# Ratio attention: q in pieces of 512 positions, k in two fixed halves, eight loop bodies written out

**Profiler page.** The page is one execution under the profiler, slowest core; times in us unless marked ns, Lnnn a source line. Parts: engine busy times, 40 slices in busy tenths (PEclk is TensorE's granted clock), DMA queues, the critical chain, the costliest instruction groups (busy, mean ns, idle before and its releaser), DMA issues. The chain is left out here.

```text
span 5028.9 us, 103187 instructions
## 1 busy us (share of the span) xinstructions
PE 4738.2 (94%) x24954; PEld 1990.0 (40%) x24954; DVE 3796.7 (75%) x5638; ACT 3475.0 (69%) x4607; POOL 3173.3 (63%) x2078
## 2 busy tenths in 40 slices
PE   7689999999999999999999999679999898999899
PEld 4323333333333333333333333237677345777544
DVE  7778888888888888888888888656766235676433
ACT  5578888888888888888888888435555223555432
POOL 5779999999999999999999999422221102222110
PEclk9889999999999999999999999889999999999999
DMA  4532022022012102202202200320000000000000
GB/s 143 158 43 30 6 30 31 5 31 30 13 24 31 24 12 30 31 5 31 30 6 30 31 5 6 106 74 4 4 4 2 17 0 25 4 4 4 1 13 21
DMA packets 104103, 138.73 MB, mean 28 GB/s; under 512 B 41432, under 2 KB 77440, under 8 KB 97920
## 3 DMA queue, kind: packets, MB, share of 16 engines
q1 hardware_dynamic: 104064, 138.26, 13.5%
HBM read 92.05 MB, written 46.14 MB: 27 GB/s over the span
## 5 line engine op out<-in xcount | busy, mean ns | idle before, releaser
L672 POOL TENSOR_TENSOR y<-y 128x1024 f32<-128x1024 f32 x1408 | 2653.1, 1895 | 286.2 <-ACT y L758 262.1
L794 DVE TENSOR_TENSOR wt<-ps_n,y 128x512 f32<-128x512 f32 x4096 | 2541.9, 682 | 353.7 <-PE ps_n L696 311.6
L758 ACT ACTIVATE y<-ps_d 128x1024 f32<-128x1024 f32 x2048 | 2014.1, 1021 | 377.5 <-PE ps_d L690 372.2
L696 PE MATMUL ps_n<-qr,kr 96*128 x4096 | 1397.1, 382 | 0.0
L690 PE MATMUL ps_d<-qf,kf 96*128 (+1 forms) x4102 | 1224.5, 380 | 0.4 <-ACT y L758 0.4
L703 PE MATMUL ps_o<-wt,v_pair 128*32 128x512 f32 x8200 | 1092.5, 605 | 5.6 <-POOL v_pair L679 2.2
L696 PEld LDWEIGHTS ps_n<-qr,kr 96*128 x4096 | 395.5, 97 | 1295.7 <-issue 1045.9
L766 ACT ACTIVATE y<-y 128x1024 f32<-128x1024 f32 x640 | 673.2, 1052 | 0.0
L690 PEld LDWEIGHTS ps_d<-qf,kf 96*128 (+1 forms) x4102 | 399.8, 98 | 377.7 <-issue 50.2
L1280 ACT ACTIVATE wa_pr<-wa_sm,wa_mn 128x256 f32<-128x256 f32 x512 | 254.2, 498 | 324.3 <-DVE wa_mn L1363 324.3
L1107 POOL TENSOR_TENSOR wa_u<-wa_u,wa_vs 128x256 f32<-128x256 f32 x64 | 46.6, 729 | 660.8 <-DVE wa_vs L1331 660.8
(11 more groups left out here) (155 smaller groups left out, 4063.5 us busy)
## 6 DMA issues: line engine op xcount, KB each, us to landing
qk_part<-p SPq DMA_DIRECT2D x48, 512.0 KB, 3.3
value_groups<-osb SPq DMA_DIRECT2D x512, 32.0 KB, 1.6
og<-value_groups SPq DMA_DIRECT2D x32, 512.0 KB, 7.4
qf<-qk_part SPq DMA_DIRECT2D x96, 128.0 KB, 4.4
kf<-qk_part SPq DMA_DIRECT2D x96, 128.0 KB, 7.7
qr<-qk_part SPq DMA_DIRECT2D x96, 128.0 KB, 10.9
kr<-qk_part SPq DMA_DIRECT2D x96, 128.0 KB, 14.2
xn<-in_L_attn_x SPq DMA_DIRECT2D x8, 512.0 KB, 4.7
```

The source lines that it names most:

```text
L672: nc.gpsimd.tensor_tensor(y[:, r], y[:, r], y[:, r], ALU.mult).then_inc(sq_pool, 1)
L696: nc.tensor.matmul(ps_n[:, tile % NRING, :], kr[:, ds(k_at + tile * P, P)], qr[:, ds(q_at, CH)], start=True, stop=True).then_inc(num_done, 1)
L758: nc.scalar.activation(y[:, u % YRING], ps_d[:, u % 2], ACT.Abs_reciprocal_sqrt).then_inc(rsqrt_done, 1)
L794: nc.vector.tensor_tensor(wt[:, tile % WRING, :], ps_n[:, tile % NRING, :], y[:, u % YRING, tile % 2, :], ALU.mult).then_inc(w_ready, 1)
```

**Starting point.**

| what | value |
|---|---|
| median of 3 runs | 5034.0 us (5031.27 to 5038.87) |
| profiled execution, its own time | 5030.69 us |
| span of the profile | 5028.9 us, 103187 instructions |
| PE busy (TensorE matmul) | 4738.2 us, 94% |
| DVE busy (VectorE) | 3796.7 us, 75% |
| ACT busy (ScalarE) | 3475.0 us, 69% |
| POOL busy (GpSimd) | 3173.3 us, 63% |
| squares on POOL | x1408, 1895 ns each |
| products on DVE | x4096, 682 ns each |
| transfers (DMA queue q1) | 138.26 MB, 13.5% of 16 engines |

**Task.**

```python
q = jax.nn.elu(q) + 1
k = jax.nn.elu(k) + 1
rot_q = apply_rope(q)
rot_k = apply_rope(k)
attn_num = jnp.einsum('bhid,bhjd->bhij', rot_q, rot_k)
attn_denom = jnp.einsum('bhid,bhjd->bhij', q, k)
attn_weights = attn_num / attn_denom
out = jnp.einsum('bhij,bhjd->bhid', attn_weights, v)
```

**Patch.** k of two heads lies in two fixed halves of `kf` and `kr`. q is no longer held by the head: `qf` and `qr` have two slots of 512 positions, and the piece for body n + 2 is loaded into the slot that body n has left, by 12 loads of 16 KB. The loads of k, 12 of 128 KB to a head, keep their place. One semaphore counts the loads of k, one the loads of each slot. TensorE's loop of one body becomes an outer loop over pairs of heads, in which each head has a loop of three turns over two bodies and then two more bodies, so that eight bodies stand in the program and every address in q and k is a constant. The matmuls, their number, shapes and order stay. The programs of the other three compute engines stay too.

```diff
@@ -585,10 +585,10 @@
         def sem(name):
             return t.enter_context(nc.semaphore(name))
 
-        qf = sb("qf", [KROWS, 2 * N], BF16)
-        kf = sb("kf", [KROWS, 2 * N], BF16)
-        qr = sb("qr", [KROWS, 2 * N], BF16)
-        kr = sb("kr", [KROWS, 2 * N], BF16)
+        qf = sb("qf", [KROWS, 2, CH], BF16)
+        kf = sb("kf", [KROWS, 2, N], BF16)
+        qr = sb("qr", [KROWS, 2, CH], BF16)
+        kr = sb("kr", [KROWS, 2, N], BF16)
         y = sb("y", [P, YRING, 2, CH])
         wt = sb("wt", [P, WRING, CH])
         v_pair = sb("v_pair", [P, NB, 2 * E])
@@ -596,7 +596,8 @@
         ps_d = t.enter_context(nc.psum_tensor("ps_d", [P, 2, 2, CH], F32))
         ps_n = t.enter_context(nc.psum_tensor("ps_n", [P, NRING, CH], F32))
         ps_o = t.enter_context(nc.psum_tensor("ps_o", [P, CH], F32))
-        head_loaded = sem("head_loaded")
+        k_loaded = sem("k_loaded")
+        q_loaded = [sem("q_loaded0"), sem("q_loaded1")]
         cleared = sem("cleared")
         den_done, num_done = sem("den_done"), sem("num_done")
         rsqrt_done = sem("rsqrt_done")
@@ -605,7 +606,7 @@
         out_copied, v_staged, out_stored = sem("out_copied"), sem("v_staged"), sem("out_stored")
         block = t.enter_context(nc.Block())
 
-        LOADS = 4 * len(QPART)
+        LOADS = 16 * 2 * len(QPART)
 
         RS0, W0, AV0, STORED0 = 2, 2 * YRING, WRING - GROUPS, 16 * GROUPS + ONE
         PAIR = 2 * NC
@@ -624,40 +625,62 @@
 
         @block.sync
         def _(sp):
-            def load_head(row, at):
-                for (dst, f, qk, order) in ((qf, 0, 0, QPART), (kf, 0, 1, KPART), (qr, 1, 0, QPART), (kr, 1, 1, KPART)):
+            def load(dst, order, qk, row, col, n, done):
+                for f in range(2):
                     for g, part in enumerate(order):
                         rows = parts[part][2 * (2 * f + qk):2 * (2 * f + qk) + 2].rearrange("m p n -> (m p) n")
-                        sp.dma_start(dst[g * E:(g + 1) * E, ds(at, N)], rows[ds(row, E), :]).then_inc(head_loaded, 16)
-
-            def store(m, row, par, col):
-
-                sp.wait_ge(out_copied, m + 2)
+                        sp.dma_start(dst[f][g * E:(g + 1) * E, :], rows[ds(row, E), ds(col, n)]).then_inc(done, 16)
+
+            def load_k(h, par):
+                load((kf[:, par], kr[:, par]), KPART, 1, sp.snap(h * E), 0, N, k_loaded)
+
+            def load_q(h, col, slot):
+                load((qf[:, slot], qr[:, slot]), QPART, 0, h, col, CH, q_loaded[slot])
+
+            def store(n, row, par, col):
+                sp.wait_ge(out_copied, n + 2)
                 for g in range(GROUPS):
                     at = (2 * g + par) * E
                     sp.dma_start(groups_out[g, ds(row, E), ds(col, CH)], osb[at:at + E, :]).then_inc(out_stored, 16)
 
-            def head(h, par, load_next):
-                row, nxt = sp.snap(h * E), sp.snap(h * E + E)
-                if load_next:
-
+            def next_q(n, slot, row, col):
+                sp.wait_ge(num_done, n * TILES + TILES)
+                sp.wait_ge(q_loaded[slot], (n // 2) * LOADS + LOADS)
+                load_q(row, col, slot)
+
+            def head(h, par, more):
+                row = sp.snap(h * E)
+                if more:
                     sp.wait_ge(num_done, h * (NC * TILES) + 1)
-                    sp.wait_ge(head_loaded, h * (16 * LOADS) + 16 * LOADS)
-                    load_head(nxt, (1 - par) * N)
-                else:
-
-                    sp.wait_ge(head_loaded, 16 * LOADS * H)
-                    sp.sem_inc(head_loaded, 16 * LOADS)
-                with sp.Fori(0, NC) as ic:
-                    store(h * NC + ic, row, par, sp.snap(ic * CH))
-
-            load_head(0, 0)
+                    sp.wait_ge(k_loaded, h * LOADS + LOADS)
+                    load_k(h + 1, 1 - par)
+                with sp.Fori(0, NC // 2 - 1) as i:
+                    for slot in range(2):
+                        n = sp.snap(h * NC + i * 2 + slot)
+                        next_q(n, slot, row, sp.snap(i * (2 * CH) + (2 + slot) * CH))
+                        store(n, row, par, sp.snap(i * (2 * CH) + slot * CH))
+                for slot in range(2):
+                    n = sp.snap(h * NC + (NC - 2 + slot))
+                    if more:
+                        next_q(n, slot, sp.snap(h * E + E), slot * CH)
+                    elif slot == 0:
+
+                        sp.wait_ge(num_done, n * TILES + TILES)
+                        sp.wait_ge(q_loaded[0], BODIES // 2 * LOADS)
+                        sp.sem_inc(q_loaded[0], LOADS)
+                        sp.wait_ge(k_loaded, H * LOADS)
+                        sp.sem_inc(k_loaded, LOADS)
+                    store(n, row, par, (NC - 2 + slot) * CH)
+
+            load_q(0, 0, 0)
+            load_k(0, 0)
+            load_q(0, CH, 1)
             with sp.Fori(0, H // 2 - 1) as h2:
                 for par in range(2):
-                    head(h2 * 2 + par, par, True)
+                    head(sp.snap(h2 * 2 + par), par, True)
             with sp.Fori(H // 2 - 1, H // 2) as h2:
                 for par in range(2):
-                    head(h2 * 2 + par, par, par == 0)
+                    head(sp.snap(h2 * 2 + par), par, par == 0)
             sp.wait_ge(out_stored, 16 * GROUPS * BODIES + STORED0)
 
         @block.gpsimd
@@ -685,16 +708,15 @@
 
         @block.tensor
         def _(pe):
-            def den(k_at, q_at, u):
+            def den(par, slot, u):
                 for j in (0, 1):
-                    mm = nc.tensor.matmul(ps_d[:, u % 2, j, :], kf[:, ds(k_at + (2 * u + j) * P, P)], qf[:, ds(q_at, CH)],
+                    mm = nc.tensor.matmul(ps_d[:, u % 2, j, :], kf[:, par, (2 * u + j) * P:(2 * u + j + 1) * P], qf[:, slot],
                                           start=True, stop=True)
                 mm.then_inc(den_done, 1)
 
-            def numerator(n, k_at, q_at, tile):
-                pe.wait_ge(w_ready, n * TILES + (bank_before(tile) + 1 + W0))
-                nc.tensor.matmul(ps_n[:, tile % NRING, :],
-                                 kr[:, ds(k_at + tile * P, P)], qr[:, ds(q_at, CH)],
+            def numerator(nt, par, slot, tile):
+                pe.wait_ge(w_ready, nt + (bank_before(tile) + 1 + W0))
+                nc.tensor.matmul(ps_n[:, tile % NRING, :], kr[:, par, tile * P:(tile + 1) * P], qr[:, slot],
                                  start=True, stop=True).then_inc(num_done, 1)
 
             def values(quad):
@@ -703,8 +725,42 @@
                     nc.tensor.matmul(ps_o[32 * g:32 * g + 32, :], v_pair[:, tile, :], wt[:, tile % WRING, :],
                                      start=(quad == 0), stop=(quad == QUADS - 1)).then_inc(av_done, 1)
 
+            def body(h, i2, par, slot, last):
+
+                n = pe.snap(h * NC + i2 * 2 + slot)
+                nt = pe.snap(n * TILES)
+                nu = pe.snap(n * UNITS)
+                par_nx, slot_nx = (1 - par if last else par), 1 - slot
+
+                def ahead(u):
+                    if u == UNITS:
+                        pe.wait_ge(q_loaded[slot_nx], ((n + 1) // 2) * LOADS + LOADS)
+                        if last:
+                            pe.wait_ge(k_loaded, (h + 1) * LOADS + LOADS)
+                    pe.wait_ge(rsqrt_done, nu + (u - 1 + RS0))
+                    if u < UNITS:
+                        den(par, slot, u)
+                    else:
+                        den(par_nx, slot_nx, u - UNITS)
+
+                for quad in range(QUADS):
+                    tile, u = GROUPS * quad, 2 * quad + AHEAD
+                    numerator(nt, par, slot, tile)
+                    ahead(u)
+                    numerator(nt, par, slot, tile + 1)
+                    numerator(nt, par, slot, tile + 2)
+                    ahead(u + 1)
+                    numerator(nt, par, slot, tile + 3)
+
+                    pe.wait_ge(w_ready, nt + (tile + W0))
+                    if quad == 1:
+                        pe.wait_ge(v_staged, n // PAIR + 1)
+                        pe.wait_ge(out_copied, n + 1)
+                    values((quad - 1) % QUADS)
+
             pe.wait_ge(cleared, 2)
-            pe.wait_ge(head_loaded, 16 * LOADS)
+            pe.wait_ge(q_loaded[0], LOADS)
+            pe.wait_ge(k_loaded, LOADS)
 
             for g in range(GROUPS):
                 nc.tensor.matmul(ps_o[32 * g:32 * g + 32, :], v_pair[:, 0, :], wt[:, 0, :], start=True, stop=False)
@@ -712,37 +768,14 @@
                 if u >= 2:
                     pe.wait_ge(rsqrt_done, u - 1 + RS0)
                 den(0, 0, u)
-            with pe.Fori(0, BODIES) as n:
-                at = n % (2 * NC)
-                nxt = (n + 1) % (2 * NC)
-                q_at, k_at = at * CH, (at // NC) * N
-                q_nx, k_nx = nxt * CH, (nxt // NC) * N
-
-                def ahead(u):
-                    if u == UNITS:
-
```

(30 more changed lines are left out.)

**Forecast.** The prediction took TensorE, with its matmuls following without a break, to bound the kernel. It summed 5034 - 8 (earlier start) + 5 (fetches at jumps back) to near 5031 us and predicted 5030 us, range 5012 to 5065.

**After the run.** About level: a run takes 0.24% more time than it did.

The changed kernel takes 5045.41 us (median of 14 runs, 5039.87 to 5052.36), the kernel before 5033.43 us (14 runs, 5030.07 to 5038.87): 1.0024 times as long, 95% interval 1.0016 to 1.0032. That is 12.0 us slower.

The account below looks back on a forecast made before the run.

Parts of the forecast that it names:

- the jump back may need a fetch: At the outer loop's seven jumps back: eight bodies may not stay resident; 1.6 us each, 11 us, counted half, 5 us.
- all that is spared on the sequencer is hidden behind the queue of matmuls: In TensorE's loop, mid-stage: sparing register addresses and the remainders and quotients gives 0 us for 128 bodies.
- TensorE starts about 8 us earlier: At the stage's start: with k's loads and 12 small q loads first, TensorE starts near 260, 8 us earlier.
- the many small loads of q cost nothing: During the stage: the smaller, more numerous q loads run beside the matmuls and cost nothing.
- The rival with 39 jumps: TensorE's loops: inner jumps of 16 heads also fetch, 39 at 1.6 us, 62 us, about 5088; slower by over 0.2%: 0.28.

**Why the prediction was wrong.**

The forecast was 5030 us, slightly faster or no change; it came out 12.0 us slower, at 5045.4 against 5033.4. The cause is the jump back over eight written-out bodies, whose code has to be fetched again. Seven times the branch of TensorE's outer loop takes 3.35 to 3.89 us, where the branch of the old loop took 0.21, TensorE runs dry for 2.5 to 3.1 us, 19.8 in all, and after five of these stops it is granted 1.2 instead of 2.4 GHz for a while, which costs 11.0 us more in the profiled execution. Against these 30.8 us stand 14.5 us that the change gains: 16.3 us slower in the two profiled executions, 12.0 by the medians. The time lies inside the range given, 5012 to 5065 us; the direction was missed. With these jumps written out the kernel took 5022.4 us, 23 us less than the changed kernel, with half as much code in the loop and 15 outer jumps 5026.3 us, and with nothing changed in the old kernel but eight bodies in a loop of 16 turns 5106.4 us.

Step by step:

- **That the jump back may need a fetch, and that it happens seven times: right.** The prediction named it and counted it in the sum. The size was wrong twice, and this is the step that failed. It took 1.6 us for a fetch, from the landing of a small store, and then halved it for doubt, 5 us in all; the stops measured 2.8 us each on average, 19.8 us. And it left out what an idle TensorE does to its own clock: 11.0 us in the profiled execution. That makes 31 us there, where 5 had been put; by the medians with and without the long jumps it is 23. The row of a store's landing was the nearest to hand, but a branch that needs code takes more than one transfer: the packet of instructions starts 1.0 to 1.5 us after the branch begins, takes 0.9 to 1.3 us, and the branch ends 1.3 to 1.6 us after it is in. One row was misread as well: the one instruction packet in 2600 us of the kernel before is on SyncE's queue (q14), and TensorE's (q8) had none in that stretch; no term of the sum hangs on it.
- **That all that is spared on the sequencer is hidden behind the queue of matmuls, 0 us: nearly right, but wrong by 7.6 us.** The comparison of two values groups, one with the loop's branch behind it and one without, showed that register work in a full queue costs nothing. It did not look at the one place in a body where the queue is empty. The sixth quad of each body waits for ScalarE. There the timelines of the weight loads stand like this, in the kernel before and then in the changed one:

```profile
1201.75 0.31 PEld L696 LDWEIGHTS ps_n<-qr,kr 96*128 x2
1202.43 0.22 PEld L690 LDWEIGHTS ps_d<-qf,kf 96*128 x2 [0.37 <-issue]
```

```profile
651.05 0.10 PEld L719 LDWEIGHTS ps_n<-qr,kr 96*128 96x128 bf16 x1
651.43 0.15 PEld L713 LDWEIGHTS ps_d<-qf,kf 96*128 96x128 bf16 x2 [0.28 <-ACT y L791]
```

  Before, the wait for ScalarE sits on the register instruction that works out the address of k, and the weight load comes 95 ns after that has begun ("issue"). Now the weight load itself carries the wait (the releaser is ScalarE). Quad six falls from 2.88 to 2.83 us, a body from 22.79 to 22.73. Where k's address went back to a register, with the new loads, the body went back to 22.79 us; where only q's did, with the old loads, it stayed at 22.73.
- **That TensorE starts about 8 us earlier, as k comes first and the rest of q later: right in mechanism, 6.3 us in size** (267.76 to 261.44 us; the loads began 1 us later than before, at 241.67 against 240.70, so from the first load to TensorE's start it is 7.3 us less). With the old loads and the new loops the start was at 268.01 us again.
- **That the many small loads of q cost nothing: right.** TensorE's list of waits has none on them.
- **The rival with 39 jumps, the inner ones among them, at 5088 us: did not happen.** The inner loops of two bodies jump back in 0.22 us. What it said of a jump that leaves the resident code holds for the long ones, at a higher price: in the old kernel with eight bodies in a flat loop 15 of them cost 72 us.

Counted in the records of TensorE's instructions, from branch to branch and each inner loop once, eight bodies of the changed kernel are 2467, four bodies with k's address in a register 1491. At the first length each jump back waits for a packet, at the second none does. The Trainium skill, in "Runtime: NRT & Kernel Launch", section "Instruction fetch mechanics", gives TensorE an instruction memory of 128 KiB or 2048 instructions, refilled in blocks of 16 KiB, and says that a taken branch out of the current window of two pages "forces a DMA fetch of the target page before execution can continue". The packets of the trace are of that size (1.39 MB in 85), and 2048 lies between the two lengths. The window of two pages, 512 instructions, is not what the runs show: a loop of four bodies, and inner ones of two bodies with over 600 records, jump back without a stop. The measurement decides.

Open are the exact length at which the stops begin, between 1491 and 2467 records, which wasn't tried, and why two of the seven stops (of 2.5 and 2.9 us) had no fall of the clock behind them. The length of the stop alone does not decide it: with the changed loops and the old loads, the longest of seven stops (3.1 us) had no fall and the shortest (2.5 us) had one. That a stop is 3.5 us with the flat loop and 2.8 with the nested one goes with one more packet of instructions, which starts within 0.2 us of the branch's beginning in each jump of the flat loop and in none of the other; that it is the reason was not tried.

**What to carry to other kernels.**

Constant addresses bought time here only where a matmul's wait had sat on the instruction that makes its address, and that was 0.06 us in 22.8. Before bodies are written out inside a loop, count the engine's instructions between the jump and its target and look at the branch's own duration and at the instruction queue: a short loop jumps in 0.2 us, code of 64 bodies that ran straight on had no stop, but a loop too long to stay resident paid 3 to 5 us a turn on the busiest engine. Price a stop of TensorE with what the clock does after it.

**What the runs showed that was not expected.**

- A jump back over eight bodies holds TensorE's sequencer for 3.35 to 3.89 us (4.12 to 4.54 in the flat loop), twice and more the 1.6 us from issue to landing of a 32 KB store.
- A stop of under 3 us can be enough to halve the granted clock for 3.4 to 6.8 us after it. That was 11.0 us on top of 19.8, over a third of the damage. It is not a fixed sum: the same seven jumps with the loads of the kernel before had 6.5 us of it.
- In each of the seven long branches one packet of instructions comes in, 1.0 to 1.5 us after the branch begins, and the branch ends 1.3 to 1.6 us after the packet is in. The four-body loop's branches have no packet and take 0.21 us.
- Straight code of 64 bodies' worth of instructions, with loops of two bodies in it, came in by 71 packets without one stop.
- The program of SyncE has grown as well with the loads of q (33 packets on its queue q14 from 400 to 3000 us, against 1 before), but its branch still takes 0.05 us, and nobody waits for it.
